# GNN kernel, first layer: where the second picked values of each step are kept

### What is the reference?

```python
z = feat @ W                      # 3125 x 2
el = z @ attn_l                   # per node
er = z @ attn_r                   # per node
e = leaky_relu(el[edge_src] + er[edge_dst], 0.2)
...
```

### What does the change do?

The second product of TensorE (3 columns per item) goes to `er_picked`, a view of four PSUM banks (2 to 5) with four columns per item, 1760 columns in all, at an address that depends on the step. It stays there until stage 4, and the copy of 12 columns in each step to `spare` is gone; the pick's multiply now signals `picks_done`. Stage 4 sums the three parts with one reduction out of PSUM, where it had two additions out of SBUF.

```diff
-        er_picked = spare[:, 2048:2048 + 3 * ITEMS].rearrange("p (w k) -> p w k", k=3)
+        er_picked = banks[:, 2:6, :].rearrange("p b c -> p (b c)")[:, 0:4 * ITEMS].rearrange("p (w k) -> p w k", k=4)
...
-                        ins = pe.matmul(bank[slot][:, CHUNK * VALS + u * 3:CHUNK * VALS + u * 3 + 3], place_ring[:, slot, 1, e],
+                        ins = pe.matmul(er_picked[:, bass.ds(t * CHUNK + u, 1), 0:3].rearrange("p a k -> p (a k)"), place_ring[:, slot, 1, e],
                                         er_parts[:, bass.ds(t * CHUNK + u, 1), :].rearrange("p a k -> p (a k)"), start=True, stop=True)
...
                     dve.tensor_tensor(picked[:, slot, :, :, :], bank[slot][:, 0:CHUNK * VALS].rearrange("p (u v n) -> p u v n", u=CHUNK, v=2),
-                                      tile_mask[:, mask_slot, :, :].unsqueeze(2).broadcast_to([P, CHUNK, 2, NODE_TILES]), ALU.mult)
-                    dve.tensor_copy(er_picked[:, bass.ds(t * CHUNK, CHUNK), :].rearrange("p u k -> p (u k)"),
-                                    bank[slot][:, CHUNK * VALS:CHUNK * VALS + CHUNK * 3]).then_inc(picks_done, 1)
+                                      tile_mask[:, mask_slot, :, :].unsqueeze(2).broadcast_to([P, CHUNK, 2, NODE_TILES]), ALU.mult
+                                      ).then_inc(picks_done, 1)
...
-                c.link(dve.tensor_tensor(er_edges, er_picked[:, :, 0], er_picked[:, :, 1], ALU.add))
-                c.link(dve.tensor_tensor(er_edges, er_edges, er_picked[:, :, 2], ALU.add))
+                c.link(dve.tensor_reduce(er_edges, er_picked[:, :, 0:3], X_AXIS, ALU.add))
```

### Where does the old version spend its time?

How to read it: one execution, slowest core, us unless ns; L and a number is a source line. 1 busy time by engine, 2 the same in 40 slices (tenths; PEclk the granted TensorE clock), 3 DMA queues, 4 the chain that set the end, 5 groups by cost and what they waited for, 6 DMA issues and landing times. The chain is left out here.

```text
span 1890.3 us, 37031 instructions
## 1 busy us (share of the span) xinstructions
PE 1422.7 (75%) x8212; PEld 953.0 (50%) x8212; DVE 1390.9 (74%) x3708; ACT 755.8 (40%) x2366; POOL 1038.6 (55%) x1187
## 2 busy tenths in 40 slices
PE   1755528757777777777772788999999999999887
PEld 1645417533333333333341445667767767777642
DVE  4878877846555555555584765699999999999967
ACT  0422208631111111121161652465655566556555
POOL 3255500047777777777705505677777777777400
PEclk9555555878677777777786898999999999999995
DMA  4667710157777777777724325466667667666522
GB/s 106 188 173 192 191 35 8 54 173 224 224 225 223 224 220 217 216 232 217 213 77 78 98 68 160 123 189 195 192 191 198 192 191 192 195 190 191 152 77 90
DMA packets 329791, 311.61 MB, mean 165 GB/s; under 512 B 173044, under 2 KB 267150, under 8 KB 328741
## 3 DMA queue, kind: packets, MB, share of 16 engines
q1 hardware_dynamic: 268485, 168.81, 31.4%
q0 software_dynamic: 45328, 123.85, 23.9%
q10 hardware_dynamic: 15808, 17.04, 2.7%
HBM read 230.71 MB, written 78.75 MB: 164 GB/s over the span
## 5 line engine op out<-in xcount | busy, mean ns | idle before, releaser
L1929 POOL DMA_INDIRECT arena<-l_table,src_idx x440 | 463.8, 1054 | 245.5 <-issue 99.7
L1200 POOL DMA_INDIRECT arena<-gcn_table,src_idx x440 | 419.5, 953 | 291.9 <-POOLq L1065 154.0
L1305 PE MATMUL banks<-arena,onehot 128*128 128x272 f32 x880 | 366.2, 547 | 157.7 <-DVE onehot L1316 48.9
L1351 DVE TENSOR_TENSOR acc<-acc,banks 128x272 f32 x440 | 192.3, 437 | 225.0 <-PE banks L1305 219.2
L1305 PEld LDWEIGHTS banks<-arena,onehot 128*128 128x128 f32 x880 | 194.4, 251 | 300.5 <-issue 118.4
L2101 ACT ACTIVATE x<-banks 128x512 f32<-128x512 f32 (+1 forms) x233 | 138.1, 593 | 274.2 <-PE banks L2008 133.1
L1259 ACT ACTIVATE place_ring<-banks,ones 128x512 bf16<-128x512 f32 x110 | 75.6, 687 | 427.1 <-PE banks L1291 424.9
L2002 PE MATMUL banks<-xr_parts,place_ring 128*128 x1320 | 219.2, 276 | 15.5 <-DMA place_ring<-places_d 7.8
L2147 ACT ACTIVATE x<-arena,wbuf 128x64 f32<-128x64 f32 x880 | 222.3, 341 | 2.3 <-PE banks L2071 1.5
L2302 DVE TENSOR_TENSOR acc<-acc,banks 128x264 f32 x440 | 184.8, 420 | 24.1 <-DVE acc L2302 14.6
L2008 PE MATMUL banks<-arena,ident 128*128 128x260 f32 x660 | 199.5, 384 | 0.0
(11 more groups left out here) (394 smaller groups left out, 2347.3 us busy)
## 6 DMA issues: line engine op xcount, KB each, us to landing
onehots_d<-onehot SPq DMA_DIRECT2D x110, 256.0 KB, 2.9
onehot<-onehots_d SPq DMA_DIRECT2D x56, 256.0 KB
acc<-src_rows_d SPq DMA_DIRECT2D x110, 128.0 KB, 3.8
acc<-dst_rows_d SPq DMA_DIRECT2D x110, 128.0 KB, 4.2
places_d<-place_ring SPq DMA_DIRECT2D x110, 128.0 KB, 3.3
place_ring<-places_d SPq DMA_DIRECT2D x110, 128.0 KB
place_ring<-attr_parts_d SPq DMA_DIRECT2D x440, 32.0 KB
x<-onehots_d SPq DMA_DIRECT2D x54, 256.0 KB
```

Source lines behind the costliest of these rows:

```text
L1200: pool.indirect_dma_start(g_ring[:, t % RING, 0:FEAT], None, gcn_table, bass.IndirectOffsetOnAxis(ap=src_idx[:, t:t + 1], axis=0)).then_in ...
L1305: pe.matmul(bank[u % ACC_BANKS][:, 0:GCN_COLS], onehot[:, u, :], g_ring[:, u, :], start=True, stop=True).then_inc(summed1, 1)
L1351: dve.tensor_tensor(into, into, bank[t % ACC_BANKS][:, 0:GCN_COLS], ALU.add).then_inc(added1, 1)
L1929: pool.indirect_dma_start(slots[:, t % SLOTS, :], None, l3_table, bass.IndirectOffsetOnAxis(ap=src_idx[:, t:t + 1], axis=0)).then_inc(rows ...
```

### How long did it take before?

| where | what | figure |
|---|---|---|
| whole span | VectorE busy | 1390.9 us (74%) |
| 96 to 247 us | VectorE busy | 120.46 of 151 us |
| 96 to 247 us | TensorE busy, its granted clock | 85.88 us, 0.50 |
| 96 to 247 us | DMA engines' mean busy share | 0.71, 184 GB/s |
| stage 3, L862 | `places`, 128x1024 bf16, x110 | 502 ns each |
| stage 3, L872 | `pick` multiply, 128x200, x110 | 358 ns each |
| stage 3, L874 | copy out of 12 columns, x110 | 158 ns each |
| stage 3, L879 | `add`, 128x200 to 128x8, x110 | 350 ns each |
| later stage, L2197 | a reduction 128x1040 to 128x16 on VectorE | 1228 ns each |

### What was expected?

Loads through a ring of four were taken to set most of stage 3's pace, VectorE the rest. The copies' 1.8 us, with no difference from stage 4, made a gain of about 2 us: 1890.0 us, range 1884.5 to 1893.5.

### What happened to the run time?

Run time went up by 0.68%.

The changed kernel took 1906.17 us (median of 6 runs, 1904.44 to 1909.02) against 1892.07 us before (median of 6, 1891.17 to 1893.27): a ratio of 1.0068, 95% interval 1.0056 to 1.0081, so it is slower by some 14 us. The profiled execution took 1906.67 us, its span is 1904.9 us.

A forecast was written before the change was run, and what follows sets the result against it.

The forecast's parts named there:

- a step in which the loads set the pace and the copy is mostly hidden: Stage 3: loads set most of the pace; only 22 copies of 0.08 us lie on the path, gaining 1.8 us.
- Stage 4's two additions against one reduction: Stage 4: two additions, 1.55 us together, become one reduction of 1320 elements, about 1.5 us; no difference.
- TensorE writes the same three columns elsewhere and has slack in most steps: Stage 3, TensorE: moving the small product's output was taken to cost nothing; no size given for the slack.
- The strongest way to the other side: Stage 3, TensorE: step-dependent output address, 0.05 us per product, 5 us net on half the steps, 1897 us; slower 0.12.

### Why was the prediction wrong?

The main cause of the outcome: the change gives each of the 440 items a second address that TensorE's sequencer must work out from a register, and with this the items of a step, four products each, start 0.26 to 0.31 us apart on TensorE in place of 0.15 to 0.19 (medians). TensorE's stream for a step, with its share of the loop turn, grows from 1.07 us at the shortest to 1.50 us, past the 1.37 us at which the stage ran on average, and stage 3 becomes 13.3 us longer. With the output address made constant, and all else as changed, the kernel was level with the one before (ratio 0.9993); with one such address added to another product of the kernel before, and nothing of the change in it, the kernel took 1910.13 us against 1894.52 us.

Point by point:

- The forecast was 1890.0 us, a gain of about 2 us from a step in which the loads set the pace and the copy is mostly hidden. That part was borne out as far as it goes: with the copy gone and the output address constant, the gain was 1.3 us with an interval that holds zero, and stage 3 was 2.2 us shorter in the trace, far from the 8.8 us that the removed copies add up to.
- Stage 4's two additions against one reduction: foreseen as no difference, 1.55 us against 1.57 us measured.
- The step that failed is "TensorE writes the same three columns elsewhere and has slack in most steps". The same columns were indeed written, and the bank made no difference, but the slack was taken as enough without a figure for it, and TensorE's control instructions were left out. In the kernel before, a step's products take about 0.77 us (202.82 to 203.59), which makes 0.6 us of a 1.37 us step look free. With the spacing between steps and the turns of the loop TensorE needed up to 1.07 us a step, so 0.30 us was free. The change adds 0.43 us: two steps went from 2.14 us at the shortest to 3.01 us.
- The strongest way to the other side was named with the right mechanism, the output address that depends on the step, and with the wrong price: 0.05 us for each item, 0.2 us a step, effective on half the steps, 1897 us and a small chance. Its own sum was off as well: 0.2 us on 55 steps is 11 us, less 1.8 us for the copies 9 us, which gives 1901 us. Measured, a second address costs 0.11 us for each item: 0.89 us for the eight items of two steps (2.12 us at the shortest with the output address constant, 3.01 us after). The trace of before did not show that price. It had one such instruction for each item, 64 ns each, median, and at 64 ns more for each item a step would need 1.33 us by estimate (2.14 us plus 8 x 0.064 us, halved), still within 1.37 us. And the effect was not on half the steps. Once TensorE's stream is longer than the pace of the loads, it sets nearly every step: VectorE waited for TensorE's products 93 times. A range that ended at 1893.5 us had no room for this.
- That the cost is mostly a threshold was shown by giving only two of the four items the second address: items 0.30, 0.27 and 0.15 us apart in one step, 1.27 us a step at the shortest, and 1894.06 us against 1894.01 us, ratio 0.9998 (0.9989 to 1.0008).

Why a single such address is nearly free, 0.15 us in most items as with constants, and the second costs 0.11 us though its instruction takes only some 70 ns, was not settled. No run here isolates it, and no trace has a single such address at a granted clock of 1.00. What was seen is that the items with two addresses keep their 0.26 us or more (medians) whether the granted clock is 0.50 or 1.00. By that measurement the limit lies with the instruction stream and not with the array. The Trainium skill, page "TensorE: Matmul & The Clock Gate", section "Wait — 56ns, not 53.3ns?", says that the sequencer runs at 1.2 GHz whatever the array does; the traces agree in that the distance did not follow the array's clock.

### What carries over to other kernels?

On TensorE an address made from a register was an instruction of its own here, outside the busy time. Before moving one onto TensorE, or adding one, list that engine's control instructions for the line in question, and measure the engine's shortest step, the turn of the loop included, against the pace of whatever sets the time now. The length of the instruction alone (64 to 70 ns) would have been too low a price: the measured one was 0.11 us for each item. Work taken off an engine that already waits for loads gives next to nothing, while the same change can push another engine, idle by its busy share, over the threshold. Where the address is wanted all the same, take the item's other one away or give it to fewer items, which both brought the time back to that of before here, or unroll the loop: unrolling by four gave back some 7.8 of the 14 us.

### What did the runs show of the hardware that was not expected?

- The name of a wait can be wrong where the engine was busy with control instructions: the 0.41 us ahead of the first product after a loop turn was put down to VectorE's multiply, which ended at the same moment but was not the one waited for. In the kernel unrolled by four the same 0.41 us stood at 202.33 and 208.03 us, four steps apart in place of two. In the kernel before with one address added to a large product, the same 0.41 us was put down to "issue", a wait for nothing that the profile shows.
- A turn of TensorE's loop is not small. Its branch alone, in the kernel after and beside that of VectorE's loop (instruction, count: shortest/median/longest ns):

```profile
L69 PEldq COMPARE_BRANCH  x54: 83/215/234, 98.6 to 259.3; - x54
L69 DVEq COMPARE_BRANCH  x13: 50/56/69, 111.1 to 255.4; - x13
```

  TensorE's branch took 215 ns, median, and VectorE's 56 ns in the same trace. The Trainium skill, page "Advanced Engine Details and Errata", section "Control Flow Timing", gives about 108 ns for a compare-and-branch. The measurement decides: here it is twice that on TensorE and half of it on VectorE.
- Whether stage 3 ran at a granted clock of 0.50 or 1.00 hardly moved the time. In the seven traces a mean clock of 0.80 to 0.81 over the whole span goes with 0.50 in stage 3, and one of 0.88 to 0.90 with 1.00. By this reading, runs of the changed kernel at 0.901 and 0.894 took 1906.35 and 1909.02 us, and the four at 0.803 to 0.809 took 1904.44 to 1906.67 us.
